# One exponential of 1024 columns for the first two parts of a head's transposed scores

## The edit

The exponentials of the first two parts, in banks 4 and 5, are one instruction of 1024 columns, which waits until both parts are computed and adds 2 to `exped` when it ends. The exponential of the third part is as it was. TensorE's program and its waits are unchanged.

```diff
                 hd = GH * g + j
-                for n, width in enumerate(WIDTH):
-                    act.wait_ge(S["st_ps"], 48 * b + 3 * hd + n + 1)
-                    act.activation(PT[:, g % 2, j, 512 * n:512 * n + width], PS[:, 4 + n, 0:width], ACT.Exp,
-                                   scale=SCALE).then_inc(S["exped"], 1)
+                act.wait_ge(S["st_ps"], 48 * b + 3 * hd + 2)
+                act.activation(PT[:, g % 2, j, 0:1024].rearrange("p (a k) -> p a k", a=2), PS[:, 4:6, :], ACT.Exp,
+                               scale=SCALE).then_inc(S["exped"], 2)
+                act.wait_ge(S["st_ps"], 48 * b + 3 * hd + 3)
+                act.activation(PT[:, g % 2, j, 1024:1280], PS[:, 6, 0:256], ACT.Exp,
+                               scale=SCALE).then_inc(S["exped"], 1)
```

## The program it belongs to

```
xn = layernorm(x)
q, k, v = split(einsum('btd,ed->bte', xn, w_qkv))          # 16 heads of 16
scores = einsum('bhqd,bhkd->bhqk', q, k) / sqrt(16) + causal_bias
attn = softmax(scores, axis=-1)
s = einsum('bhqk,bhkd->bqhd', attn, v) @ w_out.T
x = x + s * silu(ffn(xn))                                  # first block
...
x = x + hyena(layernorm(x)) * silu(mixture_of_experts(layernorm(x)))   # second block
```

## Baseline

| what | before |
|---|---|
| time, median of 3 runs | 1013.96 us (1012.75 to 1016.27) |
| time of the profiled execution | 1019.63 us |
| its span | 1017.9 us |
| TensorE (PE) busy | 946.1 us, 93% |
| weight loads (PEld) busy | 714.3 us, 70% |
| VectorE (DVE) busy | 690.3 us, 68% |
| ScalarE (ACT) busy | 468.4 us, 46% |
| GpSimd (POOL) busy | 342.3 us, 34% |
| chain of waits that ended last, largest shares | PE 33%, issue 30%, POOL 16%, DVE 9%, ACT 4% |
| ScalarE waiting for transposed scores (L1053) | 117.2 us, 86 times |
| TensorE's weight loads waiting for exponentials (L1316) | 18.8 us, 52 times |

### Profiler output for the unedited kernel

How to read it: one execution, slowest core, us unless ns; L and a number is a source line. 1 busy time by engine, 2 the same in 40 slices (tenths; PEclk the granted TensorE clock), 3 DMA queues, 4 the chain that set the end, 5 groups by cost and what they waited for, 6 DMA issues and landing times.

```text
span 1017.9 us, 18938 instructions
## 1 busy us (share of the span) xinstructions
PE 946.1 (93%) x5844; PEld 714.3 (70%) x5844; DVE 690.3 (68%) x1451; ACT 468.4 (46%) x871; POOL 342.3 (34%) x605
## 2 busy tenths in 40 slices
PE   8789999999999999999999999885899998999996
PEld 6666876775776776776686766564666777888885
DVE  6474676577677677577677567555475438999998
ACT  5446445555546546546636635542222334444441
POOL 5223213713614613623622542443000028633320
PEclk9899979999999999999999999888899999999999
DMA  7955735534644644634634640066877652544421
GB/s 282 114 156 87 174 133 82 126 145 68 139 149 64 126 165 65 120 136 92 97 139 90 96 141 3 23 217 220 267 232 213 212 191 95 171 130 142 143 83 42
DMA packets 88187, 136.70 MB, mean 134 GB/s; under 512 B 9987, under 2 KB 63939, under 8 KB 86084
## 3 DMA queue, kind: packets, MB, share of 16 engines
q1 hardware_dynamic: 69636, 100.75, 40.6%
q10 hardware_dynamic: 12352, 18.48, 5.4%
q0 software_dynamic: 6144, 16.79, 5.3%
HBM read 79.36 MB, written 55.57 MB: 133 GB/s over the span
## 4 chain that ended last, share of the span: by engine, by line
PE 33%; issue 30%; POOL 16%; DVE 9%; ACT 4%; DMA 3%; SPq 1%; POOLq 0%; DVEq 0%; ACTq 0%
PE PS L2032 7%; POOL PT L1850 6%; POOL slots_in L664 4%; PE PS L317 3%; POOL h L1833 3%; PE PS L373 3%; PE PS L1067 3%; PE PS L1053 3%; PE PS L1025 3%; PE PS L828 2%; PE PS L2015 2%; POOL idle_p L1844 2%; PE PS L340 1%; PE PS L408 1%; DVE tmp L481 1%
## 5 line engine op out<-in xcount | busy, mean ns | idle before, releaser
L1562 DVE TENSOR_REDUCE Mneg<-PS 128x2 f32<-128x1024 f32 (+2 forms) x192 | 195.1, 1043 | 67.3 <-PE PS L1029 66.0
L1316 ACT ACTIVATE PT<-PS 128x512 f32<-128x512 f32 (+1 forms) x384 | 172.5, 529 | 119.1 <-PE PS L1053 117.2
L1844 POOL TENSOR_TENSOR idle_p<-neghalf 128x1 f32<-128x1 f32 x128 | 25.2, 197 | 305.6 <-ACT PT L1316 305.6
L1025 PE MATMUL PS<-ks,qs 96*128 96x256 f32 (+3 forms) x512 | 121.5, 347 | 3.2 <-issue 2.1
L1053 PE MATMUL PS<-qs,ks 96*128 96x512 f32 (+3 forms) x512 | 121.0, 354 | 2.6 <-ACT PT L1316 1.5
L1053 PEld LDWEIGHTS PS<-qs,ks 96*128 96x128 f32 x512 | 87.9, 192 | 36.9 <-ACT PT L1316 18.8
L828 PE MATMUL PS<-xnT,Wgu 128*128 128x512 f32 x384 | 103.3, 410 | 6.0 <-DVE h L1505 5.9
L2032 PE MATMUL PS<-Wes,xbT 128*128 x336 | 99.0, 404 | 4.6 <-issue 2.5
L1850 POOL TENSOR_SCALAR_AFFINE_SELECT PT<-PT 128x256 f32<-128x256 f32 x256 | 99.1, 411 | 0.0
L1067 PE MATMUL PS<-PT,V 128*32 128x512 f32 (+3 forms) x1024 | 89.4, 457 | 5.1 <-POOL PT L1850 4.4
L828 PEld LDWEIGHTS PS<-xnT,Wgu 128*128 128x128 f32 x384 | 69.9, 191 | 29.0 <-DVE h L1505 9.4
(11 more groups left out here) (239 smaller groups left out, 1594.1 us busy)
## 6 DMA issues: line engine op xcount, KB each, us to landing
qs<-qk_parts SPq DMA_DIRECT2D x96, 128.0 KB
ks<-qk_parts SPq DMA_DIRECT2D x96, 128.0 KB
slots_out<-yb ACTq DMA_DIRECT2D x28, 384.0 KB, 3.2
xb<-slots_in SPq DMA_DIRECT2D x83, 128.0 KB, 2.7
qk_parts<-qhl SPq DMA_DIRECT2D x16, 512.0 KB, 2.7
qk_parts<-khl SPq DMA_DIRECT2D x16, 512.0 KB, 3.0
xn2T_parts<-xn2T SPq DMA_DIRECT2D x8, 1024.0 KB, 4.9
xT<-xn2T_parts ACTq DMA_DIRECT2D x7, 1024.0 KB
```

The source lines that it names most:

```text
L1025: pe.matmul(out, qs[:, hd, P * qt:P * qt + P], ks[:, hd, 0:keys], start=n % a_bank == 0, stop=False, skip_group_check=True)
L1316: act.activation(PT[:, g % 2, j, 512 * n:512 * n + width], PS[:, 4 + n, 0:width], ACT.Exp, scale=SCALE).then_inc(S["exped"], 1)
L1562: dve.tensor_reduce(out=Mneg[:, 0, qt, heads[0]:heads[-1] + 1], in_=all_of, op=ALU.max, axis=AX.X, negate=True).then_inc(S["maxed"], 1)
```

## A guess before measuring

The prediction took TensorE to bound the kernel: 4.4 us lost in each of 8 sequences, 35 us in all, of which 27 us were kept, gave 1041 us, between 1025 and 1054; ScalarE's 13 us saved lay off the path.

## On the chip

Slower: a run takes 7.5% more time than it did.

The changed kernel takes 1093.92 us (median of 10 runs, 1084.77 to 1101.51), the kernel before 1015.19 us (median of 10, 1009.64 to 1026.58). The ratio is 1.0754, with a 95% interval of 1.071 to 1.0798: the change costs about 78.7 us. The medians in this document are of all runs, the ratios only of those within 1.5% of the fastest run of the same kernel.

A forecast was written before the change was run, and what follows sets the result against it.

The forecast's parts named there:

- TensorE bounds the kernel: Whole kernel: TensorE is busy for 93% of the span, in a fixed order, while ScalarE mostly waits for it.
- ScalarE's saving: On ScalarE: about 0.1 us of fixed cost for each of 128 heads, 13 us in all, off the path.
- The way in which the kernel might have gained: Waits for VectorE absorb the gaps; masks and last values start 0.1 to 0.5 us sooner: 1011 us; faster 4%.
- The loop through the three score banks: Between heads: bank 4 free about 2.0 us after a head's start, before about 1.14; heads start 1.7, 1.5, 1.2 apart.
- 0.3 at the end: End of each sequence: the last masks end some 0.3 us later, with TensorE waiting.
- a discount for slack: Over 8 sequences: waits TensorE already has for VectorE and GpSimd absorb some of 35 us; 27 us kept.
- the rival, that short waits in plenty lower it: The experiments' theory, not the prediction's: the slower loop's short waits lower the clock; 1083 us expected with 1 added.

## Afterwards

### Why the prediction was right about the loop and wrong about the time

The prediction was 1041 us with a range of 1025 to 1054, slower with 90%; measured were 1093.92 us. The direction was right, the size far off.

**The main cause.** About half of the loss, 39 to 45 of 78.7 us, and most of the 53 us by which the forecast fell short come from where ScalarE loads its table and the clock that follows; the rest is the longer loop through the score banks. The long exponential adds 2 to a semaphore instead of 1; with that, its wait for the scores became an instruction of its own, and the compiler put the table load of each sequence behind this wait instead of ahead of it. TensorE then stood idle for 1.27 us, and behind this gap came 10 to 14 us at a granted clock of 0.50, in each of the sequences 2 to 7. With the same two exponentials, but adding 1 each and the waits counted to match, the kernel took 1055.0 us instead of 1093.92. With the 2 kept and only the table loaded early it took 1048.8 us. With the three old exponentials and only the table loaded late it took 1037 to 1056 us instead of 1015.99. The three runs agree in direction, from both sides; the last is the least sure in size, since its clock fell in some sequences and held in others.

**TensorE bounds the kernel, and ScalarE's saving is worth nothing.** Right. ScalarE was busy 6.4 us less, 462.0 us against 468.4. The prediction had expected 13 us, 0.1 us for each head; in the traces the three exponentials of a head took 1.36 us and the two take 1.30 (331.34 to 332.64 us), 0.06 less. It changes nothing in the sum. The way in which the kernel might have gained, that VectorE's waits absorb the gaps, did not come about: VectorE's waits for the row scores grew from 66.0 to 122.2 us.

**The loop through the three score banks.** Right in its mechanism, and for each sequence somewhat too large. The reckoning was that a head's banks come free about 2.0 us after its first matmul: 0.92 us until the exponential can start and 1.02 us for it, then the hand-over. With 1 added, so without the table's effect, heads follow each other every 1.85 us; the start came 0.77 us after the first matmul and not 0.92, since waiting for the second part costs 0.23 us and not 0.38. The delay was put at 4.4 us in a sequence: 0.8 to 1.0 us in each of three stages, 1.5 in the fourth, and 0.3 at the end. Measured from one stage's first transposed scores to the next one's, in a steady sequence at full clock of each kernel, it was 1.0, 0.7, 0.7 and 1.1 us, and nothing at the end (44.26 us from the last head's transposed scores to the next sequence's first, before and with 1 added): 3.5 us in all. For eight sequences that would be 28 us, an estimate, close to the 27 us that the prediction kept after a discount for slack. That closeness is in part luck, since the discount had no reckoning behind it and the sum before it, 35 us, was too high.

The whole kernel with 1 added was 39 us slower than before, and so 11 us more than this. In the two traces (spans of 1053.5 and 1017.9 us, 35.6 us apart) 12.1 us of the difference lie ahead of the router's first table load, where the mean clock was 0.91 against 0.97 before. Another 13.5 us lie in the five steady sequences (the loop's 17.5, less what its stretch at half clock had cost the kernel before), 9.3 us between the sixth load and the router's last hidden layer, and 0.7 us behind that. So the excess is in the first and the last sequences and is in part clock again; what set it off there was not tested. A later start alone (three exponentials, the first waiting for the second part too) cost 14.9 us (1030.87 against 1015.99), and a later release alone (the first two parts' banks given free together) 12.9 us.

**The step that failed: ScalarE's program was taken to be what the diff shows.** The sum had terms for the heads and stages, and none for anything that ScalarE does once in a sequence. It put the table load at nothing without a reason. The diff changes how much one instruction adds to a semaphore, and this was read as bookkeeping. The trace before had one of the two facts that were needed: a table load of 1.28 us in each sequence, which in six of the eight hid in ScalarE's idle time just ahead of the first exponential. The other, that an exponential which adds 2 gets its wait as a separate instruction, could not be seen there, as no exponential adds 2; it showed only after the change, with 128 separate waits against 6. The load behind the wait made a gap of 1.27 us; in the kernel with the late table it cost 1.5 us where the clock held.

**The clock.** The prediction had no word and no term for it, so the second thing put at nothing was its fall. The change turned a sequence with a granted clock of 1.00 into one with 0.92. In the kernel with the late table two sequences had the same gap of 0.94 us; the one whose clock fell took 84.00 us and the other 80.35. So the fall costs 3.7 us there by itself, more than the gap ahead of it. The short waits of 0.2 to 0.8 us in the loop, which every steady sequence of the version adding 1 has, left its clock at 1.00 in four of five and cost the fifth 1.3 us: so the rival, that short waits in plenty lower it, is not the main cause.

**Together.** A steady sequence became 9.9 us longer: 3.5 us for the loop and 6.4 us for the table load behind the wait, its half clock, and the separate wait instructions (about 0.5 us of it). In the two profiled executions, whose spans differ by 76.7 us, the first sequence up to the router's table load took 14.2 us more (149.85 against 135.65), the five steady ones together 42.0 us (441.61 against 399.59), the stretch from there to the router's last hidden layer 19.9 us and everything behind it 0.6 us. The second block is as it was.

### What to carry to other kernels

Where a buffer exists once and its user is the bottleneck, joining two instructions that read it lengthens the loop at both ends: the start waits for the second part, and the release of the first waits for the whole. Reckon the time from a buffer's first write to its release and hold it against the spacing of the next writes; the instruction saved matters only on an engine that bounds.

After changing a wait or what an instruction adds to a semaphore, look at where the table loads stand in the new trace before anything else. In this kernel one dummy activation of one column ahead of the waits kept the load in an early place in all eight sequences. And where a new gap of about a microsecond comes into TensorE's stream, look at the granted clock behind it: here, with the late table, that cost 3.7 us and the gap 1.5.

### What the runs showed of the hardware

- An exponential that adds 2 had its wait as a separate instruction, 128 of 128 times for the long one; with 1 added there were 6 separate ones in the whole run. With three exponentials for each head, the second adding 2, there were 134, and the exponential of one column that adds 2 had a separate wait 8 of 8 times, so it is the 2 and not the length. They are mostly 17 ns each in the sequencer, and a sequence with 16 of them (and the early exponential of one column) took about 0.5 us longer (82.89 against 82.37 us). Whether the chip's instruction cannot hold both or the compiler chooses so was not tried.
- The table load took 1283 ns each time, and with the load behind the wait the first exponential began 1.29 us after the load's start (330.05 to 331.34 us). The Trainium skill ("ScalarE: Activation LUTs", section "What ACT_TABLE_LOAD costs") has the same 1283 ns and adds a drain of some 1380 ns; for the load behind the wait the trace shows none between load and exponential.
- The same gap of TensorE, 0.94 and 0.93 us, was followed by half clock in one sequence and by full clock in the next of one execution. Over sequences 2 to 7 it was four times of six, and for the gap of 1.27 us in the changed kernel six of six. Later in each of these sequences the changed kernel has one more gap, of 0.85 us ahead of transposed scores; half clock came within 3 us behind it in one of six. So a longer gap went with a more frequent fall, in few cases and at different places of the program.
- A fall came without a gap as well. In the kernel before, one of the sequences 2 to 7 had a stretch at half clock in its attention stages: the slow matmuls began at 140.3 us, right behind the first transposed scores of the sequence and with no idle time of TensorE over 0.3 us in the 3 us ahead of them. (A second stretch, of 6.8 us, came at the end of sequence 7, behind a gap of 0.78 us.) The gap of the late table lies close to that same place, at the beginning of the attention stages; what exactly tips the clock was not settled.
